# A two-layer gated cross-attention kernel on eight cores: the order of the first loads, of the first index chunks and of every engine's steps

## The diff under test

GpSimd's list begins with the issue of the first indices' DMA, ahead of the memset of the query places and the identity. The first chunk of indices has 352 columns and the next two 512, where it was 512, 512, 352. SyncE issues the negs, the tables and their shifted copies ahead of the second batch's ctx and x. VectorE sets `warm` first, and the warm-up products wait for that alone. All four lists of steps are new. In the lists below only the openings and the stretches that differ most are shown.

```diff
--- before.py
+++ after.py
@@ -73,7 +73,9 @@
 
 
 DOWN_COLUMNS = (OC - 1) * T + T // 2
-CHUNKS = [(w, c, min(512, n - c)) for w, n in ((0, 2 * INTER), (1, 2 * INTER), (2, DOWN_COLUMNS)) for c in range(0, n, 512)]
+SHORT = 2 * INTER % 512
+CHUNKS = ([(0, 0, SHORT)] + [(0, c, 512) for c in range(SHORT, 2 * INTER, 512)]
+          + [(w, c, min(512, n - c)) for w, n in ((1, 2 * INTER), (2, DOWN_COLUMNS)) for c in range(0, n, 512)])
 NC = len(CHUNKS)
 
 
@@ -117,45 +119,44 @@
 ORDER = {
     "pe": """
-        warm.0.0@7 warm.1.0@7 warm.2.0@7 warm.3.0@7 warm.4.0@7 warm.5.0@7 warm.6.0@7 warm.7.0@7 warm.8.0@7 warm.9.0@7 warm.10.0@7 warm.11.0@7 warm.12.0@7
-        warm.13.0@7 warm.14.0@7 warm.15.0@7 spread.0.0@0 spread.1.0@1 projk.0.0@2 projk.1.0@0 val0.0.0@1 projq.0.0@2 val0.1.0@0 projq.1.0@1 warm.100.0@3
-        warm.101.0@3 selq0.0.0@2 selq0.0.1@0 warm.102.0@3 selk0.0.0@3 selk0.0.1@4 lut.0.0@2 maxp0.0.0@6 selk0.1.0@0 maxp0.0.1@4 selk0.1.1@3 maxp0.0.2@6
-        lut.0.1 maxp0.0.3@4 lut.0.2 maxp0.0.4@6 lut.0.3 maxp0.0.5@4 warm.103.0@0 warm.104.0@0 lut.1.0@3 turn0.0.0@2 maxp0.0.6@6 selq0.1.0@1 selq0.1.1@0
-        maxp0.0.7@4 expp0.0.0@0 expp0.0.1@6 warm.105.0@2 warm.106.0@2 warm.107.0@2 warm.108.0@2 maxp0.1.0@4 maxp0.1.1@0 lut.1.1 turn0.0.1@2 expp0.0.2@6
-        expp0.0.3@4 pvv0.0.0@2 expp0.0.4@6 maxp0.1.2@0 maxp0.1.3@4 pvv0.0.1 pvd0.0.0 pvd0.0.1 expp0.0.5@6 expp0.0.6@0 expp0.0.7@4 lut.1.2 lut.1.3 turn0.1.0@6
-        pvv0.0.2 expp0.1.0@0 expp0.1.1@6 maxp0.1.4@4 pvd0.0.2 pvv0.0.3 maxp0.1.5@4 maxp0.1.6@0 pvd0.0.3 maxp0.1.7@6 expp0.1.2@4 pvv0.1.0@3 pvd0.1.0
-        expp0.1.3@0 lut.2.0@4 lut.2.1 turn0.1.1@5 pvv0.1.1 lut.2.2 expp0.1.4@6 expp0.1.5@0 pvd0.1.1 lut.2.3 lut.3.0@5 expp0.1.6@6 expp0.1.7@0 pvv0.1.2
...
+        warm.0.0@7 warm.1.0@7 warm.2.0@7 warm.3.0@7 warm.4.0@7 warm.5.0@7 warm.6.0@7 warm.7.0@7 warm.8.0@7 warm.9.0@7 warm.10.0@7 warm.11.0@7 spread.0.0@0
+        spread.1.0@1 projk.0.0@0 warm.100.0@2 warm.101.0@2 warm.102.0@2 warm.103.0@2 warm.104.0@2 warm.105.0@2 warm.106.0@2 projq.0.0@0 warm.107.0@2
+        selk0.0.0@1 selk0.0.1@2 projk.1.0@3 val0.1.0@1 val0.0.0@4 selq0.0.0@0 selq0.0.1@2 lut.0.0@5 maxp0.0.0@6 lut.0.1 projq.1.0@0 maxp0.0.1@2 maxp0.0.2@6
+        lut.0.2 lut.0.3 maxp0.0.3@2 selq0.1.0@0 selq0.1.1@4 maxp0.0.4@6 lut.1.0@0 maxp0.0.5@2 warm.108.0@4 warm.109.0@4 warm.110.0@4 warm.111.0@4 maxp0.0.6@6
+        turn0.0.0@4 maxp0.0.7@2 warm.112.0@1 expp0.0.0@4 selk0.1.0@1 selk0.1.1@6 expp0.0.1@4 expp0.0.2@2 turn0.0.1@1 expp0.0.3@6 lut.1.1 maxp0.1.0@4
+        pvv0.0.0@1 pvd0.0.0 expp0.0.4@2 expp0.0.5@4 maxp0.1.1@6 lut.1.2 lut.1.3 pvv0.0.1 maxp0.1.2@2 maxp0.1.3@6 pvd0.0.1 lut.2.0@0 expp0.0.6@4 expp0.0.7@2
+        lut.2.1 pvv0.0.2 turn0.1.0@6 pvd0.0.2 maxp0.1.4@4 expp0.1.0@6 maxp0.1.5@2 pvv0.0.3 pvd0.0.3 expp0.1.1@4 lut.2.2 expp0.1.2@2 expp0.1.3@6 lut.2.3
+        pvv0.1.0@4 pvd0.1.0 maxp0.1.6@2 pvv0.1.1 maxp0.1.7@6 pvd0.1.1 turnx1.0.0@5 lut.3.0@2 lut.3.1 up0.0.0@5 up0.0.1 turn0.1.1@3 up0.0.2@6 up0.0.3 up0.0.4@7
+        expp0.1.4@0 up0.0.5 down0.0.0@3 up0.0.6@5 up0.0.7 rank.0.0@6 lut.3.2 down0.0.1 down0.0.2 expp0.1.5@6 down0.0.3 down0.0.4 down0.0.5 down0.0.6
...
     "act": """
-        load.0.0 placek.0.0 placeq.0.0 placek.0.1 gates.0.0 placek.0.2 takemrow.0.0 placeq.0.1 placeq.0.2 takemrow.1.0 khigh.0.0 value0.0.0 khigh.1.0
-        qhigh0.0.0 value0.1.0 mask.0.0 evq0.0.0 evk0.0.0 evq0.0.1 evk0.0.1 qhigh0.1.0 evk0.1.0 mask.0.3 evk0.1.1 mask.1.0 place.0.0 mask.1.3 evq0.1.0 evq0.1.1
...
+        load.0.0 gates.0.0 placeq.0.0 placeq.0.1 placeq.0.2 takemrow.0.0 placek.0.0 placek.0.1 placek.0.2 takemrow.1.0 khigh.0.0 qhigh0.0.0 evk0.0.0 evk0.0.1
+        mask.0.0 evq0.0.0 value0.0.0 evq0.0.1 mask.0.3 qhigh0.1.0 mask.1.0 evq0.1.0 evq0.1.1 mask.1.3 value0.1.0 khigh.1.0 place.0.0 k1high.0.0 expp0.0.0
+        evk0.1.0 evk0.1.1 expp0.0.1 expp0.0.2 expp0.0.3 mask.2.0 expp0.0.4 place.1.0 expp0.0.5 mask.2.3 expp0.0.6 expp0.0.7 mask.3.0 expp0.1.0 expp0.1.1
+        expp0.1.2 expp0.1.3 k1high.1.0 place.2.0 mask.3.3 takex1.0.0 mask.4.0 gelu.0.0 gelu.0.1 gelu.0.2 gelu.0.3 gelu.0.4 gelu.0.5 gelu.0.6 gelu.0.7
...
     "dve": """
-        blanks.0.0 kblank.0.0 ident16.0.0 stats.0.0 stats.1.0 ktake.0.0 scale.0.0 ktake.1.0 ramps.0.0 scale.1.0 negrows.0.0 maskany.0.0 qrest0.0.0
-        negplace.0.0 table.0.0 mask.0.1 negrows.1.0 mask.0.2 maxp0.0.0 maxp0.0.1 maxp0.0.2 maxp0.0.3 maxp0.0.4 shift0.0.0 qrest0.1.0 maxp0.0.5 add0.0.0
-        maxp0.0.6 maxp0.0.7 mask.1.1 shift0.0.1 maxp0.1.0 add0.0.1 maxp0.1.1 mask.1.2 maxp0.1.2 maxp0.1.3 shift0.1.0 mask.2.1 k1split.0.0 mask.2.2 add0.1.0
...
+        blanks.0.0 kblank.0.0 ident16.0.0 stats.0.0 negplace.0.0 negrows.0.0 ramps.0.0 ktake.0.0 scale.0.0 maskany.0.0 table.0.0 qrest0.0.0 stats.1.0
+        ktake.1.0 negrows.1.0 mask.0.1 scale.1.0 maxp0.0.0 mask.0.2 maxp0.0.1 qrest0.1.0 maxp0.0.2 maxp0.0.3 maxp0.0.4 shift0.0.0 maxp0.0.5 add0.0.0 maxp0.0.6
+        maxp0.0.7 shift0.0.1 mask.1.1 add0.0.1 mask.1.2 maxp0.1.0 mask.2.1 k1split.0.0 maxp0.1.1 mask.2.2 maxp0.1.2 maxp0.1.3 shift0.1.0 mask.3.1 add0.1.0
...
     "pool": """
-        qblank.0.0 ident.0.0 idx.0.0 vblank.0.0 pow.0.0 sblank.0.0 pow.1.0 idx.1.0 idx.2.0 sblank.0.1 krest.1.0 ones.0.0 krest.0.0 idx.3.0 place1.0.0 idx.4.0
-        idx.5.0 pow.0.1 idx.6.0 pow.1.1 bias.0.0 pow.0.2 qrest1.0.0 bias.1.0 pow.1.2 idx.7.0 qrest1.1.0 idx.8.0 pow.0.3 pow.1.3""",
+        idx.0.0 qblank.0.0 ident.0.0 idx.1.0 sblank.0.0 pow.0.0 ones.0.0 idx.2.0 krest.0.0 vblank.0.0 sblank.0.1 pow.1.0 idx.3.0 place1.0.0 krest.1.0 idx.4.0
+        idx.5.0 pow.0.1 idx.6.0 bias.0.0 pow.0.2 qrest1.0.0 idx.7.0 pow.1.1 bias.1.0 idx.8.0 pow.1.2 qrest1.1.0 pow.0.3 pow.1.3""",
...
@@ -373,8 +374,8 @@
         def _(sp):
             sp.dma_start(mrow1[:, :, :], a["mrow"].unsqueeze(0)).then_inc(mrow1_loaded, 16)
             sp.dma_start(xin[:, 0, :], a["x"][0]).then_inc(x_loaded[0], 16)
-            sp.dma_start(ctx0[:, 1, :], a["ctx_2048"][1]).then_inc(ctx_loaded[1], 16)
-            sp.dma_start(xin[:, 1, :], a["x"][1]).then_inc(x_loaded[1], 16)
+            sp.wait_ge(blanks_set, 3)
+            sp.dma_start(negs[0:2, :], a["negs"]).then_inc(negs_loaded, 16)
             sp.dma_start(tables[:, :], a["tables"]).then_inc(tables_loaded, 16)
 
             entries = a["tables"][:, TABLES_AT["lut"]]
@@ -382,8 +383,8 @@
             sp.dma_start(beside[64:128, 1, :], entries[0:64, :]).then_inc(beside_loaded, 16)
             sp.dma_start(beside[0:96, 2, :], entries[32:128, :]).then_inc(beside_loaded, 16)
             sp.dma_start(beside[0:64, 3, :], entries[64:128, :]).then_inc(beside_loaded, 16)
-            sp.wait_ge(blanks_set, 3)
-            sp.dma_start(negs[0:2, :], a["negs"]).then_inc(negs_loaded, 16)
+            sp.dma_start(ctx0[:, 1, :], a["ctx_2048"][1]).then_inc(ctx_loaded[1], 16)
+            sp.dma_start(xin[:, 1, :], a["x"][1]).then_inc(x_loaded[1], 16)
             sp.dma_start(first[:, SOON_N:WV_END], a["first"][:, SOON_N:WV_END]).then_inc(wv_loaded, 16)
 
             sp.wait_ge(indices_loaded[1], 16)
@@ -420,7 +421,7 @@
                 L = LAYERS[i]
                 if name == "warm":
 
-                    pe.wait_ge(blanks_set, 2)
+                    pe.wait_ge(blanks_set, 1)
                     mm(free(name, b, k)[:, 0:T], warm[:, 0:128], warm[:, 0:T])
                 elif name == "spread":
 
@@ -605,7 +606,7 @@
 
                     act.dma_start(first[:, 0:SOON_N], a["first"][:, 0:SOON_N]).then_inc(soon_loaded, 16)
                     act.dma_start(ctx0[:, 0, :], a["ctx_2048"][0]).then_inc(ctx_loaded[0], 16)
-                    act.wait_ge(blanks_set, 1)
+                    act.wait_ge(blanks_set, 2)
                     nc.scalar.activation(blank[:, 1:2], blank[:, 0:1], ACT.Tanh)
                 elif name == "gates":
                     act.wait_ge(soon_loaded, 16)
@@ -710,15 +711,15 @@
                 i = int(name[-1]) if name[-1] in "01" else 0
                 L = LAYERS[i]
                 if name == "blanks":
+                    nc.vector.memset(warm[:, :], 0.0).then_inc(blanks_set, 1)
+                    nc.vector.memset(blank[:, :], 0.0).then_inc(blanks_set, 1)
+                    nc.vector.memset(negs[:, :], 0.0).then_inc(blanks_set, 1)
+                    nc.vector.memset(ones_row[:, :], 1.0).then_inc(blanks_set, 1)
 
                     nc.vector.memset(beside[0:32, 0, :], 0.0)
                     nc.vector.memset(beside[0:64, 1, :], 0.0)
                     nc.vector.memset(beside[96:128, 2, :], 0.0)
-                    nc.vector.memset(beside[64:128, 3, :], 0.0)
-                    nc.vector.memset(blank[:, :], 0.0).then_inc(blanks_set, 1)
-                    nc.vector.memset(warm[:, :], 0.0).then_inc(blanks_set, 1)
-                    nc.vector.memset(negs[:, :], 0.0).then_inc(blanks_set, 1)
-                    nc.vector.memset(ones_row[:, :], 1.0).then_inc(blanks_set, 1)
+                    nc.vector.memset(beside[64:128, 3, :], 0.0).then_inc(blanks_set, 1)
                 elif name == "kblank":
```

(30 more changed lines are left out.)

## The program it belongs to

```python
def reference(x, ctx_2048, mask, g_xattn, g_ffn, Wq, bq, Wk, bk, Wv, bv, w_r, b_r, w1, b1, w2, b2,
              gamma, lut, gate_idx, up_idx, down_idx):          # x: 16 x 128 x 256
    x = x + jnp.tanh(g_xattn[0]) * _L0_xattn_ref(_layernorm(x), ctx_2048, mask, mask, Wq, bq, Wk, bk, Wv, bv)  # 16 heads of 8
    x = x + jnp.tanh(g_ffn[0]) * _L0_ffn_ref(_layernorm(x), w_r, b_r, w1, b1, w2, b2)   # the top half of the rows, 256 -> 1024 -> 256, gelu
    x = x + jnp.tanh(g_xattn[1]) * _L1_xattn_ref(_layernorm(x), ctx_2048, ctx_2048, gamma)   # 8 heads of 16
    x = x + jnp.tanh(g_ffn[1]) * _L1_ffn_ref(_layernorm(x), lut, gate_idx, up_idx, down_idx)
    return x

def _L1_ffn_ref(x, lut, gate_idx, up_idx, down_idx):
    gate, up = x @ lut[gate_idx].T, x @ lut[up_idx].T             # 688 x 256 each
    return (silu(gate) * up) @ lut[down_idx].T                    # 256 x 688
```

## Baseline

| | before |
|---|---|
| times of three runs | 128.69, 130.57, 130.56 us |
| median | 130.56 us |
| the profiled execution's own time | 129.04 us |
| span of its slowest core | 127.3 us (all cores 126.2 to 127.3) |
| PE busy | 116.3 us (91%) |
| VectorE (DVE) busy | 86.7 us (68%) |
| ScalarE (ACT) busy | 88.1 us (69%) |
| GpSimd (POOL) busy | 26.5 us (21%) |
| chain that ended last | PE 77%, ACT 10%, DMA 4%, SPq 4% |

### One profiled run, no edit

One profiled execution on the slowest core, in us unless ns is written; L12 is line 12 of the kernel. 1 busy time (PEld: TensorE's weight loads), 2 busy tenths in 40 slices (PEclk: granted clock), 3 DMA queues, 4 the chain that ended last, 5 costly groups with the idle time before them and its releaser, 6 DMA issues.

```text
span 127.3 us, 3442 instructions; the slowest of 8 cores (126.2 to 127.3 us)
## 1 busy us (share of the span) xinstructions
PE 116.3 (91%) x1359; PEld 78.7 (62%) x1359; DVE 86.7 (68%) x173; ACT 88.1 (69%) x133; POOL 26.5 (21%) x60
## 2 busy tenths in 40 slices
PE   5913999995999999999999999998999999999991
PEld 4603877463445455555598997565555556997980
DVE  5155499999369849898798453899988954651221
ACT  4510899989462996899982443999999899750320
POOL 6972600107010010006006234221000040200000
PEclk9975699999559999999999999999999999999999
DMA  3799999899507537000630000044700000000101
GB/s 99 140 139 129 132 205 178 287 271 215 160 0 107 95 133 118 0 0 5 95 77 0 0 0 0 5 73 91 129 0 8 0 0 8 0 0 5 41 0 41
DMA packets 4886, 9.50 MB, mean 75 GB/s; under 512 B 899, under 2 KB 2949, under 8 KB 4870
## 3 DMA queue, kind: packets, MB, share of 16 engines
q0 software_dynamic: 1296, 4.26, 21.6%
q1 hardware_dynamic: 3286, 4.75, 14.2%
q10 hardware_dynamic: 288, 0.27, 0.7%
HBM read 13.28 MB, written 0.26 MB: 106 GB/s over the span
## 4 chain that ended last, share of the span: by engine, by line
PE 77%; ACT 10%; DMA 4%; SPq 4%; issue 2%; DVE 1%; ACTq 0%
PE psum L406 76%; ACT masks L695 5%; DMA first<-in_first 4%; ACT P L664 2%; ACT QT L637 1%; PE psum L540 1%; SPq L384 1%; ACT QT L639 1%; ACT wu L701 1%; DVE QT L829 1%; SPq L383 0%; SPq L382 0%; DVE att L890 0%; SPq L386 0%; SPq L378 0%
## 5 line engine op out<-in xcount | busy, mean ns | idle before, releaser
L695 ACT ACTIVATE masks<-idx,ramp_at 128x2048 bf16<-128x2048 bf16 (+2 forms) x18 | 32.9, 1840 | 0.5 <-PE psum L406 0.5
L811 DVE TENSOR_REDUCE mx<-psum 128x4 f32<-128x1024 f32 x24 | 28.9, 1221 | 5.6 <-PE psum L406 5.3
L664 ACT ACTIVATE P<-psum 128x1024 f32<-128x1024 f32 x24 | 23.4, 1026 | 7.6 <-PE psum L406 7.6
L406 PE MATMUL psum<-masks,table 128*32 128x512 bf16 (+2 forms) x432 | 25.6, 366 | 0.0
L406 PEld LDWEIGHTS psum<-masks,table 128*32 128x32 bf16 x432 | 10.8, 97 | 8.8 <-issue 0.7
L406 PE MATMUL psum<-P,V 128*32 128x256 f32 x192 | 13.8, 408 | 0.0
L406 PE MATMUL psum<-P,ones 128*32 128x256 f32 x192 | 12.5, 382 | 0.0
L805 DVE TENSOR_SCALAR masks<-idx,tables 128x2048 bf16<-128x2048 bf16 (+2 forms) x18 | 12.1, 697 | 0.0
L406 PE MATMUL psum<-KT,QT 26*128 26x256 f32 (+1 forms) x96 | 10.9, 335 | 1.0 <-ACT P L664 0.8
L941 POOL TENSOR_SCALAR rstd<-mv 128x1 f32<-128x1 f32 x8 | 2.3, 283 | 43.1 <-DVE mv L780 43.0
L938 POOL DMA_DIRECT2D idx<-in_indices x9 | 5.3, 587 | 28.0 <-ACT masks L695 18.2
(11 more groups left out here) (135 smaller groups left out, 187.0 us busy)
## 6 DMA issues: line engine op xcount, KB each, us to landing
idx<-in_indices POOLq DMA_DIRECT2D x6, 512.0 KB, 6.6
w<-in_L_ffn_w SPq DMA_DIRECT2D x2, 1024.0 KB, 11.9
k_raw<-in_k SPq DMA_DIRECT2D x2, 512.0 KB, 4.9
idx<-in_indices POOLq DMA_DIRECT2D x2, 352.0 KB, 7.6
V<-in_v SPq DMA_DIRECT2D x1, 512.0 KB, 14.9
idx<-in_indices POOLq DMA_DIRECT2D x1, 384.0 KB, 4.6
later<-in_later SPq DMA_DIRECT2D x1, 325.0 KB, 5.2
xin<-in_x SPq DMA_DIRECT2D x2, 128.0 KB, 3.7
```

What stands on the lines that cost most here:

```text
L406: return nc.tensor.matmul(o, l, r, start=start, stop=stop, skip_group_check=True)
L664: nc.scalar.activation(P[:, n % PAIR_RING, :, :, :].rearrange("p u s t -> p (u s t)"), pair(name, b, k).rearrange("p u t -> p (u t)"), ACT ...
L695: nc.scalar.activation(to, index, ACT.Relu, bias=ramp_at[:, column:column + 1], scale=sign).then_inc(index_masks_ready["act"], 1)
L811: nc.vector.tensor_reduce(mx[i][:, b, 2 * k:2 * k + 2, :], pair(name, b, k).rearrange("p u (s t) -> p u s t", s=HALVES), AX.X, ALU.max, ne ...
```

## Expected

The prediction took the opening to be bound by loads and TensorE's fixed order. Of 3.5 us saved before the first maxima it counted 3.2: 130.56 - 3.2 is about 127.4 us, between 124.3 and 130.4.

## On the chip

Change in run time: +4.0%.

The changed kernel is slower: 135.25 us median (134.25 to 136.19, four runs) against 129.88 us for the kernel before (128.69 to 130.57, four runs). The ratio is 1.0398, 95% interval [1.0257, 1.054]. A program on all eight cores has a slower state in some of its executions: times here are medians of all runs, ratios and intervals use the runs outside that state alone, and the kernel with both index DMAs late has only two of those, so no interval.

What follows compares the result with a forecast made beforehand.

Steps and rivals of the forecast that it cites:

- when the value weights land: Opening, loads: value weights, issued behind tables and the second batch's inputs, land at 12 to 13 us, not sooner.
- the term for the traffic: Opening, DMA engines: value weights share them with indices issued some 2 us earlier, so land at 12 to 13 us.
- The term behind it: Opening, after the value weights land: query strips, their eviction and first scores take about 3 us, first maxima near 15.5 us.
- The sum: Opening: the value weights' landing plus about 3 us puts the first maxima near 15.5 us, 3.5 us earlier.
- that the saved time reaches the end: After the opening: VectorE and TensorE are nearly always busy, so 3.2 of the 3.5 us saved reach the end.
- Its way to slower: Opening and after: tables late under earlier indices, nothing saved, low clock and gaps add 2 to 3 us; 133.3 us, chance 0.08.

## Review

### Why the prediction was wrong

**The cause of the slowdown.** GpSimd's index DMAs (chunks of indices for the second layer's weights) now start too early, above all the second one, 512 KB issued at 3.8 us instead of 8 to 10 us. In the old list it stood behind a step that waits for the second batch's x; the new list took that wait from in front of it. The index DMAs fill the 16 DMA engines while SyncE's loads of tables, ctx and value weights are under way, and the first query strips need all of these. With GpSimd's list alone edited, so that the first two index DMAs go out at 2.6 and 5.8 us instead of 1.2 and 3.8, the kernel took 129.76 us instead of 135.25, and the first maxima started at 16.4 us instead of 22.0. Of the 5.5 us, 3.1 came back when only the second index DMA was moved, and 0.5, within the spread of the runs, when only the first was.

**Step that failed: when the value weights land.** The prediction put them at 12 to 13 us, with the indices issued some 2 us earlier. The first is issued 1.4 us earlier, but the same list moves the second one ahead by more than 4 us. The first value product started at 17.2 us on average, and on the slowest core the second batch's ctx, ahead of it in TensorE's list, took 12.5 us from issue to landing against 3.9 before. With the indices late the value product started at 12.1 us, inside the forecast, so the term for the traffic was the main one that was wrong. The term behind it was too small as well: the prediction left about 3 us from the value product to the first maxima, and the means show 4.8 us as changed and 4.3 us with the indices late. In the latter the query strips started at 14.06 to 14.08 us on seven cores, whether the value product had started at 10.84 or at 13.07 us: VectorE finished the rest of the queries only at 13.97 us, behind the slow operation of the last section. The sum said the first maxima would come 3.5 us earlier. They came 2.5 us later as changed, and 3.1 us earlier with the indices late.

The Trainium skill, page "DMA: Bandwidth & Descriptors", section "Queues, rings and completion order", says that each DMA engine takes turns between the queues that have work, a packet at a time. The trace does not show the turns, and whether a packet of the page is one of the profile is not shown, but the shares fit: from 3 to 5 us on core 4 of the changed kernel 27 index packets took 92.3% of the engines' time, about 1.1 us each, while 52 packets of SyncE's queue took 5.5%, about 0.03 us each. If the two queues take turns, the small packets get theirs, but each turn of the other queue lasts many times as long.

**Which load stood last was not the cause.** The order of SyncE's loads was the first suspect in the trace, since the chain of waits named ctx. With ctx and x put back in front, the kernel took 136.4 us; with only negs and tables in front of them and the small copies behind, 140.6 us. The chain then named the value weights instead, in both. A chain names the load that came last, not what held it up.

**Step that failed: that the saved time reaches the end.** The prediction counted that 3.2 of the 3.5 us saved in the opening reach the end. With the indices late the opening was 3.1 us shorter, yet the time was that of the kernel before, 129.76 against 129.96 us. On cores at a granted clock of 1.000 the span was 124.0 us, 2.3 us below the 126.3 us of the kernel before. But the slowest cores, at 0.960, had 127.4 us, against 127.3 us for the slowest core before. In the profiled executions the changed kernel's 5.1 us divide as follows: 2.4 us on cores recorded at full clock (126.3 to 128.7 us), and 2.7 us more that the slowest core lies above such a core (1.0 us before, 3.7 us after). Of the 3.7 us after, 2.4 were there at the first maxima: 23.42 us on the slowest core, 20.98 us on core 0. The step from 124.0 to 128.7 us, 4.7 us on cores whose record shows full clock, is what the early indices cost by themselves. These are profiled executions; over all runs on record the cores at 1.000 had 125.9 to 126.7 us before, 127.6 to 128.8 us as changed and 123.8 to 124.3 us with the indices late. In the profiled executions the rest of the change gave 2.3 us back on such cores and lost about as much again to the clock of the slowest cores.

A record of 1.00 has to be checked against the pace, though. On the slowest core as changed it stood at 1.00 from the start to 30 us, but its query strips ran at two paces, and so did those of cores 0 and 6, where the slower one ended only near 19 us. Two products of the same size on that core:

```profile
20.05 0.41 PE L407 MATMUL psum<-ql,place 128*128 128x256 f32 x1
...
27.30 0.28 PE L407 MATMUL psum<-qh,place 128*128 128x256 f32 x1
```

Cores where the record shows 0.50 took 0.41 us for such a product, too. So the 2.4 and the 4.7 us hold loads that came late and an opening at the slower pace as well, and the runs do not part the two.

The clock of a stretch shows where the slowest cores lost. In the kernel before, the granted clock fell to about 0.5 between 10 and 15 us on five cores, around TensorE's wait for loads, and again to 0.64 to 0.75 from 30 to 35 us. It cost little there: those five had 126.2 to 127.3 us, the three others 126.3 to 126.5. With the indices late, the two slowest cores worked at 0.50 to 0.55 from 15 to 25 us, with TensorE fully busy. Core 2 of that kernel, slowest, from 10 us on, and then core 0 of the same execution:

```profile
10.00:15.00 5.00, 2.91 (x23) 2.52 (x22) 4.64 (x18) 2.80 (x4) 1.65 (x4) 1.00 1.03 155
15.00:20.00 5.00, 5.00 (x49) 2.40 (x51) 3.13 (x6) 3.97 (x9) 1.31 (x2) 0.55 1.00 288
20.00:25.00 5.00, 5.00 (x44) 3.35 (x36) 3.55 (x4) 2.71 (x4) 0.63 (x1) 0.50 0.94 241
```

```profile
10.00:15.00 5.00, 4.08 (x28) 3.87 (x27) 4.64 (x18) 2.91 (x4) 1.65 (x4) 1.00 1.03 158
15.00:20.00 5.00, 4.88 (x70) 2.76 (x69) 4.79 (x8) 5.00 (x9) 1.31 (x2) 1.00 0.93 229
20.00:25.00 5.00, 4.26 (x44) 2.80 (x44) 4.97 (x7) 4.53 (x11) 2.48 (x8) 1.00 1.03 260
```

The two run the same program. The one whose clock fell had been busy 2.91 us of the 5 before, the other 4.08 us, in part because its products of 256 columns took 0.41 us until 11.1 us, and 0.28 on the first; the first ends 3.4 us later. That the idle time brought the clock down is argued from such pairs and was not tested. For it speaks that with only the first index DMA late TensorE was busy 0.00 to 1.96 us from 10 to 15 us, and all eight cores then had 0.50 to 0.53 from 15 to 20 us. Against it as the whole account speaks core 1 of the kernel with both late, which had been busy no longer than core 2 and kept 1.00, with the pace that goes with it, until 25 us:

```profile
10.00:15.00 5.00, 2.94 (x23) 2.54 (x22) 4.64 (x18) 2.84 (x4) 1.65 (x4) 1.00 1.03 158
15.00:20.00 5.00, 4.88 (x70) 2.76 (x69) 4.79 (x8) 5.00 (x9) 1.31 (x2) 1.00 0.97 317
25.00:30.00 5.00, 5.00 (x37) 4.08 (x34) 3.64 (x7) 3.74 (x5) 0.32 (x1) 0.66 0.93 209
```

Why one core fell and the other did not stays open.

**What the prediction had right.** Its way to slower was tables late under the earlier indices, an opening that saves nothing, and more stretches of low clock, ending at 133.3 us. The parts are those that were seen, with the second batch's ctx and the value weights as the loads that came last, but they were priced too low: the opening did not just save nothing, its first maxima came 2.5 us later, and the kernel took 135.25 us. This way was given a chance of 0.08. A warning stood in the profile: the DMA engines were already 94% busy from 5 to 10 us, so bytes issued earlier had to come at the cost of other transfers.

### What to carry to other kernels

When the DMA engines are full, list every issue that a change moves and by how much, on all queues, and add up the bytes that then lie ahead of the first load that an engine waits for; a large transfer that nothing needs soon belongs behind the small ones that everything waits for. See also what an issue stands behind in the old list: a wait that looks unrelated may be what keeps it out of the way. Before loads are reordered within a queue, look whether the list that waits wants them all: then their order moves the wait and does not shorten it. On eight cores, read a full-clock core for what a change does to the program and the slowest core for what it does to the time, and check the record of the clock against the duration of one product that recurs.

### What was not expected of the hardware

A small VectorE operation can take very long beside GpSimd. The product of 128x2 elements for the mask gate took 0.23 us on all eight cores of the kernel before, where GpSimd's memsets of V and mxw lay at 3.3 to 7.2 us. As changed and with the indices late it took 2.95 to 3.04 us on all eight cores. Core 4 of the kernel before, then core 4 with the indices late, where it ended with GpSimd's second memset:

```profile
12.33 0.23 DVE L742 TENSOR_SCALAR tgm<-anyrow,tg 128x2 f32<-128x2 f32 x1
```

```profile
8.41 2.95 DVE L743 TENSOR_SCALAR tgm<-anyrow,tg 128x2 f32<-128x2 f32 x1
...
8.65 1.80 POOL L909 MEMSET V<- 128x2048 f32 x1
...
10.40 0.94 POOL L911 MEMSET mxw<- 128x1024 bf16 x1
```

It ran from 8.41 to 11.36 us, and the memsets from 8.65 to 11.34 us. The Trainium skill, page "GPSIMD Engine Reference", section "1. Specifications", says that GpSimd shares its interfaces to SBUF with VectorE, which contend in some forms of instruction. The trace fits that: 2.95 us beside the memsets, 0.23 us without them. No run moved the memsets alone, so it is not shown that they are the cause, nor that this operation is of such a form. The table of pieces and the rest of the queries stand behind this operation on VectorE, and the first query strips wait for the latter, so it is the next thing to look at in the opening once the indices are late.

The cores of one execution differ more by their clock than most changes are worth: with the same program spans went from 123.8 to 127.4 us with the indices late, and from 131.1 to 138.3 us with the small copies last.
